# Quantised feed-forward and state-space layer of a decoder as one program, weight folding spread over the quantised tiles

### Which function is being tuned?

```python
# third: feed-forward with quantised activations and ternary weights
gate = silu(_bitlinear(x, w_gate));  up = _bitlinear(x, w_up)       # 256 -> 1024
x = _layernorm(x + _bitlinear(gate * up, w_down))                   # 1024 -> 256
# fourth: state space
Tn = T / rms * norm_scale
x, z = split(Tn @ in_w.T + in_b);  gate = sigmoid(z)
xc = depthwise_conv3(x, dw_w) + dw_b
x_conv = xc @ pw_w.T + pw_b
y = ssm(x_conv, f_...) + flip(ssm(flip(x_conv), b_...))   # u = x_conv @ win.T; h = h * Abar + u * Bbar; y = (h * C) @ wout.T
x = _layernorm(T + (y * gate) @ out_w.T + out_b)
# Abar = exp(A dt), Bbar = (Abar - 1) / A * B, with A = -exp(logA), dt = exp(logdt)
```

### What does the change do?

The two stages become one program, `quantized_and_state_space`. The splits and folds of the weights are handed out to single tiles of the quantised stage, at fixed tile numbers. Low halves and scalings go from VectorE to GpSimd; high halves stay on ScalarE; the fold's products go to bank 6 of PSUM between two uses by the turned input. The first two states are squared and normed from tile 21 on. The last two tiles are written out by hand, interleaved with the first steps of states 0, 1 and 2, and the slots begin at 0. The scan's decay and drive are computed in the attention stage, from six loads of their own.

```diff
@@ piped_attentions
+                        for dst, source in core.param_loads:
+                            sp.dma_start(dst, source).then_inc(params_in, 16)
...
+                    if s == B + 1:
+                        scan_decay()
+                    if s == B + 3:
+                        scan_drive()
@@ TensorE
+                def parameter_products(n):
+                    if n in (MIX, MIX + 1):
+                        mix(n - MIX)
+                    for q in range(DT):
+                        if n in (FOLD[q], FOLD[q] + 1):
+                            fold(q, n - FOLD[q])
+                    if n == CONSTANTS:
+                        constants_of_window()
+                    if n == CONSTANTS + 1:
+                        constants_of_taps()
...
+                            turn_hidden(n, t)
+                            up_products(n + 2, 1 - e, t)
...
+                            parameter_products(n)
+                            pe.wait_ge(row_added, n + 1)
+                            down_products(n, t)
+                            if t == 0 and not last_pair:
+                                turn_input(2 * j + e + 2)
...
+                turn_state(0)
+                turn_hidden(TILES - 2, 0)
+                gates(0)
+                pe.wait_ge(row_added, TILES - 1)
+                down_products(TILES - 2, 0)
+                inputs(0)
+                turn_hidden(TILES - 1, 1)
+                turn_state(1)
+                pe.wait_ge(row_added, TILES)
+                down_products(TILES - 1, 1)
+                inputs(1)
+                outputs(0)
+                turn_state(2)
+                gates(1)
                 for s in SLOTS:
@@ ScalarE
+                for n in range(TILES - 2):
+                    i, t = divmod(n, TT)
+                    integers_of_hidden(n, t)
+                    if n + 3 < TILES:
+                        gate_tile(n + 3, (n + 3) // TT % 2, 1 - t, (n + 3) // TT)
+                    if n == MIX + 1:
+                        copy_mixed()
...
+                    if n in range(7, 7 + 2 * len(ORDER), 2):
+                        high_half((n - 7) // 2)
+                    if n == 19:
+                        high_of_mixed()
+                    if n in (21, 23):
+                        square_state((n - 21) // 2)
@@ GpSimd
+                def parameters(i):
+                    if i == 2:
+                        first_parameters()
+                    if i in (3, 4, 5):
+                        low_half(i - 3)
+                    if i == 4:
+                        scale_wout()
+                    if i == 6:
+                        scale_gate()
+                    if i == 7:
+                        scale_mixed()
+                    if i == 9:
+                        low_of_mixed()
+                        low_half(3)
+                    if i == 10:
+                        low_half(4)
+                        low_half(5)
+                    if i in (11, 13):
+                        normalize_state((i - 11) // 2)
+                    if i == 12:
+                        low_of_taps(0)
+                    if i == 13:
+                        low_of_taps(1)
...
+                        if not last_pair:
+                            round_state(i + 2, e, i + 2)
+                        round_hidden(TT * i + 1, 1)
+                        if not last_pair:
+                            scale_inputs(i + 2, e)
+                        if not (last_pair and e == 1):
+                            round_hidden(TT * i + 2, 0)
+                        if i + 1 < B:
+                            input_statistics(i, e)
+                        parameters(i)
@@ VectorE
+                    if n == TILES - 2:
+                        sum_constants()
+                        state_lo(0)
+                finish_row(TILES - 2)
+                state_lo(1)
+                scan_states(0)
+                states_lo(0)
+                finish_row(TILES - 1)
+                gate_outputs(0)
+                scan_states(1)
+                state_lo(2)
+                gated_low(0)
+                states_lo(1)
                 for s in SLOTS:
@@ decoder
-        quantized_feed_forward(nc, core)
-        core.end_stage()
-        quant_mem.close()
...
-        state_space(nc, core)
+        quantized_and_state_space(nc, core)
         core.end_stage()
```

More of the change, by code:

```diff
@@ L1016, in largest_of_state, with scan_decay, scan_drive @@
                     nc.vector.tensor_reduce(core.x_max[:, i - B], core.X[:, i - B, :].rearrange("p (t d) -> p t d", d=D), AX.X, ALU.max, apply_absolute_value=True)
+                def scan_decay():
+                    p = core.param
+                    dve.wait_ge(params_exp, 1)
+                    nc.vector.tensor_mul(p["a_dt"], p["neg_a"], p["dt"]).then_inc(decay_in, 1)
+                    nc.vector.tensor_scalar(p["small"], p["neg_a"], SMALL_A, None, ALU.is_lt)
+                    dve.drain()
+                    nc.vector.tensor_scalar(p["usual"], p["small"], -1.0, 1.0, ALU.mult, ALU.add)
+                    dve.drain()
+                    nc.vector.scalar_tensor_tensor(p["denom"], p["neg_a"], -1.0, p["usual"], ALU.mult, ALU.mult)
+                    dve.drain()
+                    nc.vector.tensor_add(p["denom"], p["denom"], p["small"])
+                    dve.drain()
+                    nc.vector.reciprocal(p["denom"], p["denom"])
+                    dve.drain()
+                def scan_drive():
+                    p = core.param
+                    dve.wait_ge(decay_exp, 1)
+                    nc.vector.scalar_tensor_tensor(p["frac"], p["decay"], -1.0, p["denom"], ALU.add, ALU.mult)
+                    nc.vector.tensor_mul(p["small"], p["small"], p["dt"])
+                    dve.drain()
+                    nc.vector.scalar_tensor_tensor(p["frac"], p["frac"], p["usual"], p["small"], ALU.mult, ALU.add)
+                    dve.drain()
+                    nc.vector.tensor_mul(p["drive"], p["frac"], p["b_in"])
                 for s in SLOTS:
@@ L1094, in quantized_feed_forward @@
[L1094 to L1106, removed]
+            return core.semaphore(f"ssm_{name}")
@@ new lines, in pair, with paired @@
+        def pair(name, shape):
+            return sb(name + "_hi", shape, F32R), sb(name + "_lo", shape, F32R)
+        def paired(make, name, *rest):
+            return [make(f"{name}{n}", *rest) for n in range(2)]
+        first_row = ff_sb("first_row", [P, 1])
+        x_round, x_qT = ff_sb("x_round", [P, TT, D]), ff_sb("x_qT", [P, 2, DT, S], BF16)
+        in_scale = ff_sb("in_scale", [P, 2, 2, TT])
+        silu, hidden = ff_sb("gate", [P, 2, INNER]), ff_sb("hidden", [P, 2, INNER])
+        h_qT = ff_sb("h_qT", [P, 2, IT, P], BF16)
@@ L1108, in wide, with turned_input @@
+        ff_mean_ready, ff_rstd_ready, ff_normalized = (ff_sem(n) for n in ("mean_ready", "rstd_ready", "normalized"))
+        GATE_BANK, UP_BANK, HT_BANK, XQ_BANK, DOWN_BANK = 0, 2, 4, 6, 7
         def wide(b):
             return ps[:, b:b + 2, :].rearrange("p b n -> p (b n)")
-        def turned_state():
-            return ps[:, XT_BANK, :].rearrange("p (c s) -> p c s", s=S)
+        def turned_input():
+            return ps[:, XQ_BANK, :].rearrange("p (c s) -> p c s", s=S)
+        sb("margin", [P, 73])
@@ new lines, in quantized_and_state_space @@
+        raw = core.ssm_raw
+        norm_scale, in_b, dw_w, dw_b, pw_b, out_b = (raw[n] for n in ("norm_scale", "in_b", "dw_w", "dw_b", "pw_b", "out_b"))
+        decay, drive = core.param["decay"], core.param["drive"]
+        gate_w, out_w, wout, taps_w = pair("gate_w", [P, DT, D]), pair("out_w", [P, DT, D]), pair("wout", [P, D]), pair("taps_w", [P, DT, TAPS, P])
+        bias, edges, constant_parts = sb("bias", [P, 1]), sb("edges", [P, 2]), sb("constant_parts", [P, 1 + TAPS])
+        sb("second_margin", [P, 66])
@@ new lines, in quantized_and_state_space @@
+        squares = sb("squares", [P, 2 * TT, D])
+        square_sum, ms, inv_rms, ms_eps = (sb(n, [P, 2 * TT]) for n in ("square_sum", "ms", "inv_rms", "ms_eps"))
+        normed, half_b = sb("normed", [P, 2 * TT, D]), sb("half_b", [P, 1, D])
+        xT, gated_p, y = paired(pair, "xT", [P, DT, S + 2]), paired(pair, "gated_p", [P, DT, S]), paired(pair, "y", [P, S])
+        gate, gated = paired(sb, "gate", [P, DT, S]), paired(sb, "gated", [P, DT, S])
+        driven, states = paired(sb, "driven", [P, S]), paired(sb, "states", [P, S])
@@ new lines, in quantized_and_state_space, with inputs_before, live, halved @@
+        XT_BANK, Z_BANK, U_BANK, Y_BANK, O_BANK = 0, 1, 3, 5, 7
+        SLOTS = range(0, B + 2)
+        MIX, FOLD, CONSTANTS = 13, (23, 25), 27
+        def inputs_before(n):
+            return n // TT + 3
+        def live(i):
+            return 0 <= i < B
+        def halved(b):
+            return ps[:, b, :].rearrange("p (a s) -> p a s", s=S)
+        def tiles(i):
+            return slice(TT * (i % 2), TT * (i % 2 + 1))
```

(248 more changed lines are left out.)

381 lines of the change are left out of this document (110 added, 271 removed).

### Where does the old version spend its time?

One profiled execution on the slowest core, in us unless ns is written; L12 is line 12 of the kernel. 1 busy time (PEld: TensorE's weight loads), 2 busy tenths in 40 slices (PEclk: granted clock), 3 DMA queues, 4 the chain that ended last, 5 costly groups with the idle time before them and its releaser, 6 DMA issues. The chain is left out here.

```text
span 1906.5 us, 32873 instructions
## 1 busy us (share of the span) xinstructions
PE 1718.9 (90%) x12104; PEld 1439.4 (76%) x12186; DVE 1160.4 (61%) x2316; ACT 924.1 (48%) x1742; POOL 556.5 (29%) x905
## 2 busy tenths in 40 slices
PE   2799999999998988688679699799999999999997
PEld 2677777787877776455479699778888888888886
DVE  5467777766777776488658689644525344353533
ACT  2367777655565655466557456533324132231411
POOL 3533444113345343556448555300000000000000
PEclk8699999999999999799979799899999999999999
DMA  4955666667877764250000134230101001010000
GB/s 157 200 140 135 138 143 141 142 139 169 208 154 178 179 147 93 94 181 1 1 1 2 32 127 136 71 125 1 34 1 34 12 23 34 1 34 1 23 23 12
DMA packets 107314, 165.07 MB, mean 87 GB/s; under 512 B 13808, under 2 KB 85872, under 8 KB 102768
## 3 DMA queue, kind: packets, MB, share of 16 engines
q1 hardware_dynamic: 102032, 158.73, 32.6%
q10 hardware_dynamic: 5120, 4.20, 1.1%
HBM read 116.23 MB, written 54.00 MB: 89 GB/s over the span
## 5 line engine op out<-in xcount | busy, mean ns | idle before, releaser
L672 ACT ACTIVATE head_probs<-ps 128x512 f32<-128x512 f32 x384 | 230.4, 601 | 175.9 <-PE ps L470 102.8
L2257 ACT ACTIVATE ffn_hidden_slots<-ps,ffn_sh 128x512 f32<-128x512 f32 x128 | 88.1, 688 | 424.2 <-PE ps L2143 424.2
L927 DVE TENSOR_REDUCE head_neg_max<-ps 128x2 f32<-128x512 f32 (+1 forms) x384 | 258.5, 681 | 45.5 <-PE ps L447 32.6
L2143 PE MATMUL ps<-ffn_uT_hi,h 128*128 128x512 f32 x512 | 200.2, 391 | 2.3 <-DVE ffn_uT_lo L2300 2.3
L2143 PE MATMUL ps<-ffn_gT_hi,ffn_h 128*128 128x512 f32 x512 | 199.7, 390 | 2.0 <-DVE ffn_gT_lo L2313 2.0
L2143 PE MATMUL ps<-ffn_gT_lo,ffn_h 128*128 128x512 f32 x512 | 199.8, 390 | 0.0
L2143 PE MATMUL ps<-ffn_uT_lo,h 128*128 128x512 f32 x512 | 199.6, 390 | 0.0
L148 POOL TENSOR_TENSOR shifted<-moments,eps 128x4 f32<-128x4 f32 x8 | 1.6, 199 | 659.6 <-DVE moments L2333 659.6
L875 POOL TENSOR_SCALAR_AFFINE_SELECT head_probs<-head_probs 128x512 f32<-128x512 f32 x128 | 86.0, 673 | 209.2 <-ACT head_probs L672 208.4
L2311 DVE CAST ffn_hT_hi<-ffn_hidden_slots 128x512 fp32r<-128x512 f32 x64 | 27.4, 427 | 195.3 <-ACT ffn_hidden_slots L2257 195.3
L447 PE MATMUL ps<-keys,queries 96*128 96x512 f32 x256 | 124.2, 486 | 0.0
(11 more groups left out here) (409 smaller groups left out, 5025.3 us busy)
## 6 DMA issues: line engine op xcount, KB each, us to landing
head_split<-head_qk_hi SPq DMA_DIRECT2D x32, 512.0 KB, 3.1
head_split<-head_qk_lo SPq DMA_DIRECT2D x32, 512.0 KB, 4.3
queries<-head_split SPq DMA_DIRECT2D x64, 256.0 KB, 5.1
keys<-head_split SPq DMA_DIRECT2D x64, 256.0 KB, 6.4
queries<-head_split SPq DMA_DIRECT2D x64, 128.0 KB, 5.5
keys<-head_split SPq DMA_DIRECT2D x64, 128.0 KB, 5.9
head_raw_piece<-in_L_ffn_h_w SPq DMA_DIRECT2D x32, 256.0 KB, 3.1
state<-in_x SPq DMA_DIRECT2D x16, 256.0 KB, 6.2
```

What stands on the lines that cost most here:

```text
L672: nc.scalar.activation(probs[:, q % 2, "ABC".index(step), :], ps[:, SECOND_RING + ring[step, i, g] % 2, :], ACT.Exp, scale=scale).then_inc ...
L927: nc.vector.tensor_reduce(out, scores, AX.X, ALU.max, negate=True).then_inc(max_taken, 1)
L2143: last = nc.tensor.matmul(out_ap, a, b, start=start and n == 0, stop=stop and n == 1, **kw)
L2257: nc.scalar.activation(hidden_slots[:, n % 2], ps[:, HIDDEN_BANK + o % 4, :], ACT.Gelu, scale=scales[:, o:o + 1]).then_inc(activated, 1)
```

### What were the times without the change?

| What | Value |
|---|---|
| median of 3 runs | 1915.97 us (1915.08 to 1918.23) |
| profiled execution, its own time | 1908.22 us |
| span of the profile | 1906.5 us |
| busy share: PE, PEld, DVE, ACT, POOL | 90%, 76%, 61%, 48%, 29% |
| quantised stage, first to last turn of a hidden tile | 802.6 to 942.0 us |
| state space, first to last turn of a state | 970.5 to 1063.0 us |

### What happened to the run time?

New time over old: 1.0032, so close to no change.

The changed kernel takes 1918.55 us (median of 20 runs, 1913.05 to 1923.07), the kernel before 1912.22 us (20 runs, 1907.34 to 1918.23). The ratio is 1.0032 with a 95% interval of 1.002 to 1.0043: 6.3 us slower. The profiled execution of the changed kernel took 1916.05 us by its own time.

What follows compares the result with a forecast made beforehand. In the quantised stage no engine alone was the limit: VectorE was busy 58.1 and TensorE 58.8 of 70 us, bound in a loop. The sum was 1916 - 34 + 18 = 1900 us, range 1888 to 1912.

Steps and rivals of the forecast that it cites:

- the hollow between the two stages: From 948 to 972 us, folds run one engine after another and the first states fill the pipeline; removing it gains 34 us.
- The gain: Third state's input products estimated at about 951 to 952 us against 985.93, if quantised tiles kept their pace: 34 us.
- the price of the quantised tiles: Quantised stage: lengthening by work added on GpSimd, TensorE and ScalarE, taken as 18 us in all, most of GpSimd's share.
- GpSimd's additions: Quantised tiles: low halves, scalings and two state norms, about 20 us, just ahead of the rounding TensorE already waits for.
- the other engines' additions falling into the waits it makes: Quantised tiles: TensorE's some 9 us and ScalarE's about 11 us fall into waits GpSimd makes; 18 us lengthening in all.
- TensorE's weight products: Quantised tiles: some 9 us of products added on TensorE, taken to fall into the waits GpSimd makes.
- The rival that the prediction gave: Quantised loop: additions of GpSimd, TensorE and ScalarE, 20 + 9 + 11 = 40 us, stand one after another; about 1922 us; chance 0.07 slower.

### Why was the prediction wrong?

The forecast was 1900 us, 16 us faster: 34 us gained where the hollow between the two stages is filled, 18 us given back by slower quantised tiles. It started from 1916 us for the kernel before, which over 20 runs took 1912.2; the changed kernel took 1918.6.

**The gain was right.** It rested on the third state's input products coming some 7 us behind the last quantised tile. They come 6.7 us behind it, where it was 41.6 us: 34.9 us. Three further profiles of the same executed work show the same 6.7 us. The interleaving of the last two tiles with the first states works as read from the rows.

**The step that failed is the price of the quantised tiles.** The prediction had the mechanism and one term right: GpSimd's additions, estimated at 20 us and measured at 21.4, stand just ahead of a rounding for which TensorE already waits, in a loop in which GpSimd's own wait absorbs little of what stands behind it. Then it took 18 us for all engines together, "the other engines' additions falling into the waits it makes". The sizes were near: TensorE's weight products take 7.8 us where 9 were estimated, and ScalarE's busy time grew by 10.3 where 11 were. The overlap was not. The tiles grew by 34.3 us (139.1 to 173.4), and by 37 to 39 us in three further profiles of the same executed work (176.0 to 177.7). TensorE's additions didn't fall into the waits that GpSimd makes; they came on top of them. Of the 34.3 us, some 16 are longer waits of TensorE for the rounded input (27.0 us where it was 10.8), and TensorE's busy time in the tiles grew by 17.5 (134.2 us where it was 116.6). With 34 in place of 18 the sum gives about 1916, the time before.

**The main cause, shown.** GpSimd's weight work between the row statistics and the next rounding is what ate most of the gain. With the same work put ahead of the statistics, where GpSimd waits for VectorE anyway, the kernel took 1894.0 us, 24.5 us less, and the tiles 153.6 us. So of the 34.3 us, 19.8 hang on the place of this work.

The other 14.5 us lie in TensorE's busy time: with the work put ahead it is busy 132.1 us in the tiles, before the change 116.6, and it waits some 22 us in both. 7.8 us of this are weight products and 5.3 us the first state's turn, gates and inputs, which now run among the last tiles. The clock is in it too: from 870 to 940 us TensorE's granted clock was 1.00 before, 0.90 in the changed kernel, 0.95 with the work put ahead; in the changed kernel eight turns of a hidden tile that took 1.09 us took 1.89 at 878 us. These are means of its two levels, 1.2 and 2.4 GHz; it was the lower, the longer TensorE had waited for the rounded input in this stretch (5.1, 16.2 and 7.6 us in that order), and the work between the waits took longer. How much of the 14.5 us the clock makes, and whether ScalarE's additions have a share, stays open. The clock also differs from one execution to the next: the first profile of the changed kernel had a clock of 1.00 between 840 and 860 us, another profile of the same executed work 0.88 and tiles longer by 4.2 us, at nearly the same waits for the rounded input (27.0 and 27.2 us).

**What nobody had in the sum: the last stage, 2 to 5 us.** The change makes TensorE's program shorter, by 28 instructions as counted in the built program, and the last stage's code, which lies behind a branch that is jumped over, moves. TensorE then stood 4.3 us in its first products and the last stage took 680.2 us where it took 672.3. With 14 transposes put into the branch that is never taken, which executes nothing more, the hole went and the last stage took 674.8 us. Side by side the kernel then took 1910.8 us against 1915.8, level with the kernel before (ratio 1.0005, 0.999 to 1.002); in another timing the gain was 2.2 us, and the kernel stayed above the one before (1.002, 1.000 to 1.004). So of the 6 us by which the changed kernel is slower, 2 to 5 are this hole, and the rest fits what the tiles gave back beyond the gain: 34.3 to 38.6 us against 34.9. The kernel before with 14 transposes left out of that branch got a hole of 1.0 us and took 2.8 us more. That the place of the code sets whether there is a hole is shown. That TensorE waits for its instructions is read from the traces: they name no other wait, and in all four holes TensorE went on 1.3 to 1.5 us after a 16 KB transfer of instructions had landed. During the holes other transfers moved 372 to 427 GB/s, which may delay such a fetch; no run tells. The page "Runtime: NRT & Kernel Launch" of the Trainium skill, section "Instruction fetch mechanics", says that instructions are fetched ahead in blocks of 16 KiB by transfers of the engine's own and that a taken branch to a place outside the blocks at hand breaks this; the traces agree, with transfers of 16 KB and holes of 1.0 to 4.3 us, four to nine matmuls behind the jump.

**The rival that the prediction gave, 1922 us with everything added up in the loop, was the nearer one, in part by luck.** Its 40 us of lengthening stand against 34 to 39 measured; a chance of 0.07 was too small for it. But it added 20 us of GpSimd, 9 of TensorE and 11 of ScalarE. The traces show some 16 us of longer waits and 17.5 us or more of TensorE's busy time, part of it at the lower clock, and the last stage's hole, which it didn't have. What spoke for it stood in the profile: TensorE and VectorE each busy 58 of 70 us in a loop of waits.

### What carries over to other kernels?

Before work is handed to an engine that looks idle, find in its order the place where it waits, and put the work there: ahead of the wait, where it runs in the shadow of the others, not behind it, where the next engine already waits for the result. The same 21 us of GpSimd work cost most of themselves behind the wait and little ahead of it (24.5 us between the two orders; ahead of it, TensorE's waits in the tiles were no longer than before the change). Where a loop is bound by the round trip of several engines, take additions on the busiest of them at full price, unless a run shows that they fall into its waits. And when a stage whose code is the same gets slower, look for a hole with no releaser behind a jump, and shift the code to test it.

### What did the runs show of the hardware?

- Moving code without executing it costs or gives 2 to 5 us here by the medians: 28 instructions more or less in a branch that is never taken make TensorE stand for 1.0 to 4.3 us after the jump, or not at all. It went on 1.3 to 1.5 us after a 16 KB transfer of instructions had landed.
- After the low halves moved from VectorE to GpSimd, a 128x512 subtraction took 1.26 us, where VectorE took 0.69. The page "GPSIMD Engine Reference" of the Trainium skill, section "Performance versus the Vector engine", puts GpSimd at about half of VectorE's speed for two-input elementwise work; the traces agree, with a ratio of 1.8. Small scalings are dearer still: six on 128x128 took 3.52 us together, 0.59 each, where one on 128x256 took 0.87 to 0.94 (a rounding of that size 0.47).
- The granted clock of TensorE, a mean of its two levels, went down as its waits for GpSimd grew: 1.00, 0.95 and 0.90 from 870 to 940 us (before, GpSimd's weight work put ahead, changed), with 10.8, 13.6 and 27.0 us of waiting for the rounded input over the stage.
